# Routed experts: replies added into two token tables by the indirect DMA, in place of a table with four rows per token

## What was changed

The reply rows go to two tables of one row per token (and 128 spare rows) in place of one table of four rows per token. Tile j is added into table j % 2 by its indirect DMA, which first waits until the write of tile j-2 has landed. The two tables are cleared at the start of the first layer's cross-attention. The final sum reads one row of each table per token and makes two additions per block.

```diff
-    put("reply", np.arange(T)[:, None] * K1 + (np.arange(4)[:, None] * T * K1 + np.arange(K1)[None, :]).reshape(1, -1))
+    put("reply", np.arange(T)[:, None] + np.repeat(np.arange(4) * T, K1)[None, :])
...
-    put("limit", TOKENS * K1 + np.arange(P)[:, None] + P * np.arange(TILES)[None, :])
+    put("limit", np.tile(TOKENS + np.arange(P)[:, None], (1, TILES)))
...
-            G["replies"] = nc.dram_tensor("expert_replies", [TOKENS * K1 + P * TILES, D], F32).ap()
+            G["sums"] = [nc.dram_tensor(f"expert_sums{i}", [TOKENS + P, D], F32).ap() for i in range(2)]
...
         act.dma_start(self.G["slots"][E1 * REGION:E1 * REGION + P, :], self.G["empty"][:, :]).then_inc(self.G["emptied"], 16)
+        for i in range(2):
+            act.dma_start(self.G["sums"][i].rearrange("(i p) d -> p i d", p=P),
+                          bc(self.G["empty"][:, 0:D], 1, (TOKENS + P) // P)).then_inc(self.G["emptied"], 16)
...
-                    pool.wait_ge(self.G["emptied"], 16 * (E1 + 1))
+                    pool.wait_ge(self.G["emptied"], 16 * (E1 + 3))
...
-            nc.vector.tensor_scalar(to[:, :, D], self.part("reply", T)[:, 0:K], float(b * T * K), None, ALU.add)
+            nc.vector.tensor_scalar(to[:, :, D], self.part("reply", T)[:, 0:K], float(b * T), None, ALU.add)
...
-                sp.dma_start(groups[:, g, :],
-                             replies[b * T * K:(b + 1) * T * K, :].rearrange("(t k) d -> t (k d)", k=K)).then_inc(gathered[g], 16)
+                for i in range(2):
+                    sp.dma_start(pairs[:, g, i, :], sums[i][b * T:(b + 1) * T, :]).then_inc(gathered[g], 16)
...
-                pool.indirect_dma_start(replies[:, :], bass.IndirectOffsetOnAxis(reply_of[:, j:j + 1], 0),
-                                        rows[:, R + j % R, 0:D], None).then_inc(replied[j % R], 16)
+                if j >= 2:
+                    pool.wait_ge(replied[(j - 2) % R], 16 * ((j - 2) // R + 1))
+                pool.indirect_dma_start(sums[j % 2][:, :], bass.IndirectOffsetOnAxis(reply_of[:, j:j + 1], 0),
+                                        rows[:, R + j % R, 0:D], None, compute_op=ALU.add).then_inc(replied[j % R], 16)
...
-                dve.wait_ge(gathered[g], 16 * (b // 6 + 1))
-                chain.link(nc.vector.tensor_tensor(groups[:, g, 0:2 * D], groups[:, g, 0:2 * D], groups[:, g, 2 * D:4 * D], ALU.add))
-                chain.link(nc.vector.tensor_tensor(X[0:T, b, :], X[0:T, b, :], groups[:, g, 0:D], ALU.add))
-                nc.vector.tensor_tensor(X[0:T, b, :], X[0:T, b, :], groups[:, g, D:2 * D], ALU.add).then_inc(added, 1)
+                dve.wait_ge(gathered[g], 32 * (b // 6 + 1))
+                chain.link(nc.vector.tensor_tensor(X[0:T, b, :], X[0:T, b, :], pairs[:, g, 0, :], ALU.add))
+                nc.vector.tensor_tensor(X[0:T, b, :], X[0:T, b, :], pairs[:, g, 1, :], ALU.add).then_inc(added, 1)
```

More of the change, by code:

```diff
@@ L2782, in routed_experts @@
     R = 12
-    slots, replies, spare = G["slots"], G["replies"], E * REGION
+    slots, sums, spare = G["slots"], G["sums"], E * REGION
     with ExitStack() as stack:
@@ L2787, in routed_experts @@
         rows = sb("rows", [P, 8 * ROOM, D + 2])
-        groups = rows[:].rearrange("p (g k) d -> p g (k d)", k=K)[0:T, :, 0:K * D]
+        pairs = rows[:].rearrange("p (g i) d -> p g i d", i=2)[0:T, :, :, 0:D]
         xn, xT = sb("xn", [P, Q, D]), sb("xT", [P, DC, Q * T])
@@ L3016, in reply_rows @@
                 b = there.SENT + 2 * h
-                nc.vector.tensor_scalar(to[:, :, D], part("reply", T)[:, 0:2 * K], float(b * T * K), None, ALU.add)
+                nc.vector.tensor_scalar(to[:, :, D], part("reply", T)[:, 0:2 * K], float(b * T), None, ALU.add)
                 return i, to[:, :, D + 1]
```

## The computation

```python
x2 = _layernorm(src, ln2_g, ln2_b)
sel = jax.nn.sigmoid(x2 @ sel_w)
scores, idx = jax.lax.top_k(sel, K)                       # E = 32, K = 4, ES = 128
gate = (jax.nn.one_hot(idx, E, dtype=sel.dtype) * scores[..., None]).sum(-2)
h = jax.nn.relu(jnp.einsum('bsd,edh->bseh', x2, keys))
moe_out = jnp.einsum('bseh,ehd,bse->bsd', h, values, gate)
return src + moe_out                                      # the decoder adds its input to this
```

## The kernel as it stood

| | before |
|---|---|
| time, median of 3 runs | 3418.01 us (3408.69 to 3422.91) |
| the profiled execution's own time | 3413.68 us |
| its span | 3411.9 us |
| mean granted TensorE clock | 0.948 |
| PE / DVE / ACT / POOL busy | 88% / 69% / 49% / 24% |
| DMA, packets and bytes | 316577 packets, 351.63 MB |

### Its profile

How to read it: one execution, slowest core, us unless ns; L and a number is a source line. 1 busy time by engine, 2 the same in 40 slices (tenths; PEclk the granted TensorE clock), 3 DMA queues, 4 the chain that set the end, 5 groups by cost and what they waited for, 6 DMA issues and landing times. The chain is left out here.

```text
span 3411.9 us, 78617 instructions
## 1 busy us (share of the span) xinstructions
PE 3017.0 (88%) x28488; PEld 2120.8 (62%) x28488; DVE 2357.1 (69%) x4873; ACT 1666.6 (49%) x3240; POOL 835.5 (24%) x1093
## 2 busy tenths in 40 slices
PE   7997999999999987998997799999997999955781
PEld 6886555555555555666776466666665777744660
DVE  5997566666666655766786566666663999965666
ACT  3775555555555541333443244444443877742440
POOL 0000344444444440000000100000000144445551
PEclk9998999999999998999999899999997999968995
DMA  7000444444444420000000333323322777755557
GB/s 181 14 0 2 146 145 145 145 145 145 142 144 144 145 92 1 0 0 1 0 0 4 70 68 69 71 61 68 70 55 70 225 226 227 221 169 165 157 156 234
DMA packets 316577, 351.63 MB, mean 103 GB/s; under 512 B 104536, under 2 KB 290016, under 8 KB 316224
## 3 DMA queue, kind: packets, MB, share of 16 engines
q1 hardware_dynamic: 176128, 175.06, 19.4%
q10 hardware_dynamic: 127216, 139.94, 13.9%
q0 software_dynamic: 13008, 33.56, 2.9%
HBM read 109.49 MB, written 207.08 MB: 93 GB/s over the span
## 5 line engine op out<-in xcount | busy, mean ns | idle before, releaser
L1094 ACT ACTIVATE x_probs<-x_held,x_minus_top 112x488 f32<-112x488 f32 x256 | 177.6, 694 | 281.7 <-DVE x_minus_top L1148 281.7
L1876 DVE TENSOR_REDUCE x_top<-x_scores 112x2 f32<-112x750 f32 x256 | 231.1, 935 | 118.9 <-PE x_scores L1733 114.5
L771 POOL TENSOR_TENSOR x_rstd<-x_var,g_minus_half 112x1 f32<-112x1 f32 x128 | 74.1, 579 | 744.0 <-DVE x_var L767 744.0
L970 POOL TENSOR_TENSOR x_probs<-x_probs,x_inverse 112x488 f32<-112x488 f32 x256 | 250.6, 1000 | 10.0
L1009 PE MATMUL x_ring<-w_xkv,x_kv 128*122 128x512 f32 x512 | 242.4, 596 | 1.2 <-PEq L231 1.2
L1002 PE MATMUL x_ring<-x_kv,w_xkv 128*128 128x488 f32 x512 | 233.5, 589 | 1.8 <-ACT x_kv L1069 1.1
L1142 DVE SCALAR_TENSOR_TENSOR x_held<-x_scores,x_keep 112x976 f32<-112x976 f32 x128 | 150.3, 1175 | 108.3 <-PE x_scores L1022 100.1
L1842 ACT ACTIVATE x_probsT<-x_scores 125x1792 f32<-125x1792 f32 x96 | 159.7, 1664 | 79.7 <-PE x_scores L1752 79.7
L965 POOL TENSOR_TENSOR x_inverse<-x_sums,x_minus_one 112x2 f32<-112x2 f32 x128 | 94.6, 739 | 419.5 <-ACT x_probs L1094 419.5
L1733 PE MATMUL x_scores<-x_slots 32*112 32x375 f32 x1024 | 171.4, 538 | 27.6 <-DVE x_top L1876 14.3
L771 POOL TENSOR_TENSOR a_rstd<-a_var,g_minus_half 112x1 f32<-112x1 f32 x64 | 35.2, 549 | 581.8 <-DVE a_var L767 581.8
(11 more groups left out here) (417 smaller groups left out, 7540.9 us busy)
## 6 DMA issues: line engine op xcount, KB each, us to landing
expert_slots<-d_empty ACTq DMA_DIRECT2D x32, 3612.0 KB, 13.4
by_position<-r_by_position SPq DMA_DIRECT2D x64, 784.0 KB
r_bias<-by_position SPq DMA_DIRECT2D x64, 392.0 KB
m_rows<-expert_slots SPq DMA_DIRECT2D x143, 129.0 KB
x_kq_swapped<-x_kq_raw ACTq DMA_DIRECT2D x64, 243.5 KB
x_slots<-x_kq SPq DMA_DIRECT2D x512, 30.4 KB
m_rows<-expert_replies SPq DMA_DIRECT2D x32, 448.0 KB, 8.9
w_ctx<-in_ctx SPq DMA_DIRECT2D x32, 375.0 KB
```

What stands on the lines that cost most here:

```text
L970: self.nc.gpsimd.tensor_tensor(probs, probs, self.inverse[0:T, u:u + 1].to_broadcast([T, XK]), ALU.mult).then_inc(self.weighted, 1)
L1094: nc.scalar.activation(self.probs[u % 6][0:T, :], self.held[m % 2][0:T, i, :], ACT.Exp, scale=self.scale, bias=self.minus_top[0:T, m % 2, ...
L1876: nc.vector.tensor_reduce(self.top[0:T, g, 2 * half:2 * half + 2], self.scores[0:T, 1024 * half:1024 * (half + 1)].rearrange("t (a c) -> t ...
```

## Measured

The kernel now needs 2.2% more time.

| | before | after |
|---|---|---|
| time, median (8 runs each, same chip) | 3416.98 us (3407.45 to 3423.62) | 3492.1 us (3481.99 to 3497.19) |
| ratio, 95% interval | | 1.0218 (1.0198 to 1.0238) |
| span of the profiled execution | 3411.9 us | 3481.9 us |
| mean granted TensorE clock | 0.948 | 0.944 |
| loop, first to last start of a result write | 238.9 us | 331.9 us |

What follows compares the result with a forecast made beforehand. The prediction took the loop to be paced by waiting for the adding write two tiles back. Final sum -20, loop +32 and clearing +3 made +15 us: 3433 us, likeliest between 3390 and 3520.

Steps and rivals of the forecast that it cites:

- the final sum gets about 20 us shorter: Final sum over 32 token blocks: half of the replies fall away, 18.4 MB become 11.0 MB; 20 us taken off.
- a tile costs half of a landing plus a handover: Expert loop: tile j starts only after tile j-2 landed, so a tile costs at least (landing + handover) / 2.
- the handover is 0.3 us: Expert loop: estimated time of 0.3 us, added to each landing before halving for the cost of a tile.
- the adding write lands 1.1 us later than the plain one: Expert loop: reading the row before writing adds 1.1 us, so landing takes 3.5 us and a tile 1.9 us.
- The forecast 32 us: Expert loop: 1.9 us per tile, 0.22 us over the earlier 1.68, makes 32 us more over 143 tiles.
- a plain write with this wait would be hidden: Expert loop: (2.41 + 0.3) / 2 = 1.36 us for a plain write, under the loop's 1.68 us per tile.
- the other outcome that was offered: Expert loop: added read under 0.65 us keeps 1.68 us a tile; only final sum changes, kernel about 3398 us.
- clearing costs 3 us: Cross-attention: two tables' clears write 7.6 MB more, 28 us of spread DMA time; 3 us counted for disturbance at its start.
- the other clears are long done when they are needed: Cross-attention: the clears' DMA time is spread under this stage and they are waited for only much later.
- an adding write of 5 us is the upper end: Expert loop: an adding write of 5 us was given as the upper end of the range, a 3520 us kernel.
- the same sum: Whole kernel: final sum -20, loop +32, clearing +3 make +15 us, for a predicted 3433 us.

## Review

### Why the prediction missed the size

The main cause: each adding write waits for the landing of the write two tiles before. Over the loop such a write took 3.91 us on average (3.63 to 5.36, the 62 landings in the chain of work that ended last) from the start of its instruction to landing, and GpSimd started 0.73 us after a landing that it waited for. Two tiles thus cost 4.64 us, 2.32 a tile, where the loop took 1.68 us a tile before and 2.34 after. Over 143 tiles the loop grew from 238.9 to 331.9 us, +93.0, and the shorter final sum gave 23.9 us back. With the same additions dealt to three tables, so that the wait reaches three tiles back, the loop took 272.9 us and the kernel 3440.8; with one table 650.8 and 3813.7 us. With the additions replaced by plain writes and the wait kept the loop took 270.7 us and the kernel 3426.1.

The prediction, point by point:

- That the final sum gets about 20 us shorter, since half of the replies fall away: right. 23.9 us came back, and 42 to 45 us were left from the last write's start on in every kernel that read two tables. But the pace is no longer that of the DMA engines alone: before, SyncE waited 40.4 us in the final sum for VectorE to free buffers; now there are 64 reads in place of 32, SyncE waited 1.8 us, and it issued them one behind the other for 32.4 us, with the DMA engines busy 0.82 of the time from the loop's end on, where it was 0.91.
- That a tile costs half of a landing plus a handover: right as a form. One and two tables gave 4.58 and 2.34 us a tile, against 4.54 and 2.32 by the form with the mean landing of each run (3.81 and 3.91 us). With three tables the form gives some 1.5 us, and GpSimd's own instruction and gap, 1.86 us, took over.
- That the handover is 0.3 us: this is the first of the two terms that failed. 0.3 us is the gap between two of GpSimd's instructions when nothing is waited for. After a landing that is really waited for it was 0.73 us in every trace. It was an estimate with no row behind it, and it makes 0.2 us a tile, 31 us over the loop.
- That the adding write lands 1.1 us later than the plain one, after 3.5 us: this is the second term. It landed after 3.91 us on average, which makes 0.2 us a tile, 29 us over the loop. At the quiet end of the loop it was 3.75 us against 2.41 for a plain write. The prediction put all of that difference down to the read of the row. In fact 0.59 us of the 1.34 is the instruction, which went from 0.96 to 1.55 us, and only the other 0.75 us comes after it. The prediction did not think of a longer instruction at all. It also had the loads share a queue with these writes; the profile lists the writes on a software queue of their own, so that what they share is the DMA engines.
- The forecast 32 us, 31 for the handover and 29 for the landing make 92 of the 93 us.
- That a plain write with this wait would be hidden, at 1.36 us a tile: wrong. With plain writes and the wait the loop was 32 us longer than before, 1.91 us a tile. The 2.41 us of a landing had been read at the very end of the loop, where the slot loads were over; beside them the chain of that run shows 3.1 us on average, up to 4.4. So the other outcome that was offered, no loss in the loop if the added read costs under 0.65 us, was not open either.
- That clearing costs 3 us: 6.7 us. Large clears block ScalarE's queue at the start of cross-attention, for 6.7 us in one issue and 4.9 us in another. Most of the first was hidden, as ScalarE waited for TensorE there anyway; the second and the slower pieces behind it cost 5.6 us. That the other clears are long done when they are needed was right.
- That an adding write of 5 us is the upper end, 3520 us: by the prediction's own form it is (5 + 0.3) / 2 = 2.65 us a tile, 139 us more over the loop, and with -20 and +3 a kernel of 3540 us.

With the measured handover and landing, (3.91 + 0.73) / 2 = 2.32 us a tile, the same sum would have given 143 x 0.64 = 92 us for the loop, then -20 and +3, 75 us where 75 were measured (3492.1 against 3417.0). That it comes out so exactly is in part luck: the final sum gave back 4 us more and clearing cost 4 us more than forecast, and between the two profiled executions 5.8 us went the other way in stages that the change does not touch.

The Trainium skill, "DMA: Bandwidth & Descriptors", section "Anatomy of one DMA — SWDGE (gpsimd) path", says that most of the fixed cost of a small DMA is the receipt from the memory written, not its setup. This case's traces agree in part: after the end of its instruction the plain write took 1.45 us to land (2.41 - 0.96) and the adding one 2.2 us (3.75 - 1.55), but the instruction itself is 1.55 of the 3.75 us. The traces do not part the time after it into moving the bytes and the receipt.

The same page, section "Rules for kernel authors", says that nothing holds the bytes between the read and the write of an accumulating DMA, so that an earlier one on the same rows has to be waited for. No run here left that wait out; it is the reason why the change has it.

### What to carry to other kernels

An adding scatter turns independent writes into a chain: price it as (landing + handover) / tables in turn, beside the length of its instruction, and compare that with the pace of the loop. Read the landing where the queues are busy, and the handover from a wait that really binds; the gap between unhindered instructions is not it. When a stage waits in a ring of buffers, look at which engine ends last: here the profile's list of waits said that GpSimd waited for ScalarE, but GpSimd's last write started 22.8 us behind ScalarE's last result, some ten tiles, so it was the landing. And do not take a long issue for a cost because the numbers match: what it costs is read from the start of the next work that waits behind it.

### What the runs showed of the hardware

- The indirect DMA of 128 rows of 1 KB held GpSimd for 0.96 us with plain writes and 1.55 us with additions. Its queue took 26736 packets in place of 13008 for the same 33.56 MB, 96 more for each adding write, and 6.0% in place of 2.9% of the engines' time; with plain writes put back it was 13008 and 2.8%.
- An adding write landed after 3.8 us (median) with one and with two in flight. With three tables, at a DMA share of 0.83, the median of the landings in the chain was 3.9 us and the longest 6.2. A plain write landed after 2.4 us, and after 3.1 us on average beside the loads of slots.
- GpSimd's next write started 0.73 us after a landing that it waited for, and 0.30 us after its own last instruction where it waited for nothing.
- TensorE's granted clock over the loop was 0.98 before, 0.87 with two tables and 0.52 with one, where it worked 189, 213 and 330 us. In the chains of the two changed kernels landings follow one another, so the slower TensorE was not what these loops waited for.
- A clear of 3712 KB, issued behind another of the same size, held ScalarE's queue for 6.7 us, where an issue otherwise took 0.4 us.
